# Attention operand stacks built on chip in four row groups, with the softmax maxima as extra score rows

### Which function is being tuned?

```python
def attn(x, qkv_w, qkv_b, proj_w, proj_b):          # 16 heads of 8
    q, k, v = split(x @ qkv_w + qkv_b)
    a = softmax(einsum('bnhd,bmhd->bhnm', q, k) * 8 ** -0.5)
    return einsum('bhnm,bmhd->bnhd', a, v).reshape(b, n, c) @ proj_w + proj_b
def xattn(x, ctx):                                   # ctx: 6404 x 128
    s = einsum('eth,efh->etf', x, ctx)
    return einsum('etf,efh->eth', gelu(s) * s, ctx)
def ffn(x, gate_w, w13, w2):                         # 8 experts, top 2, 1024 tokens
    gate, up = split(einsum('th,eih->tei', x, w13))
    return einsum('tei,ehi->th', silu(gate) * up * combine(x, gate_w), w2)
x = layernorm(x + attn(x))
x = layernorm(x + xattn(x, ctx))
x = layernorm(x + ffn(x))
```

### What does the change do?

The stacks are built on chip. TensorE multiplies x by a weight replicated over four groups of 8 rows (`w_rep`), so that four heads of 32 rows each lie on the 128 partitions; ScalarE copies the result with its bias; VectorE or GpSimd rounds it, and keeps the low part in one group of rows. Operands are now fp32r in two parts. Each head's scores contract over its own 32 rows, at that row group of the array. The maxima are split in two parts by GpSimd, added to the q rows by matmuls in `turn_maxima`, and copied back by ScalarE. The weighted sums run in two halves of 256 queries, each after a pair of scores. The maxima of the second to fourth block of queries in the first unit contract over all 128 rows against `k_head`, keys with the other heads' rows zeroed by ScalarE. Three context chunks are transposed before the steps and ten in them, six of the 16 builds also in them, and GpSimd splits context columns and rows during the steps. The writes of the parts to HBM and all reads of stacks and maxima from there are gone. The diff, cut to its core:

```diff
+def build_of(b):
+
+    if b < 3 * NG:
+        g, r = divmod(b, 3)
+        return (1, g, r) if r < 2 else (0, g, 0)
+    return 0, b - 3 * NG, 1
+
...
+PROLOGUE = {0: ("build", 3), 2: ("build", 4), 4: ("build", 5), 6: ("values", 0), 8: ("context", 0), 9: ("values", 1),
+            11: ("context", 1), 12: ("build", 6), 13: ("context", 2), 15: ("build", 7), 17: ("build", 8), 19: ("build", 9)}
+IN_STEPS = {0: ("build", 10), 1: ("context", 3), 3: ("context", 4), 4: ("context", 5), 5: ("context", 6), 9: ("build", 11),
+            11: ("context", 7), 12: ("context", 8), 13: ("build", 12), 14: ("context", 9), 17: ("context", 10),
+            19: ("build", 13), 20: ("context", 11), 21: ("context", 12), 25: ("build", 14), 29: ("build", 15)}
...
+def turned_maxima_tile(u):
+
+    if u == 0:
+        return FIRST_BUILDS + sum(1 for t in range(SPLIT_AT) if between_max_tiles(t))
+    return tiles_before_step(KB * u) - GH // 2 - 1
...
-        q_stack = sb("q_stack", [P, 2, H, HALF], bf16, att)
-        k_stack = sb("k_stack", [P, H, N], bf16, att)
-        v_strip = sb("v_strip", [P, KB, H, VW], f32, att)
+        q_st = sb("q_st", [P, NG, N], f32r, att)
+        k_st = sb("k_st", [P, NG, N], f32r, att)
+        first_unit = ExitStack()
+        k_head = sb("k_head", [P, GH, N], f32r, first_unit)
...
-            def stack_k(heads, n):
-                sp.wait_ge(stack_set, 2 * n + 1)
-                sp.wait_ge(k_kept, 16 * PARTS)
-                src = kept_k.rearrange("j d h t -> (j d) h t")[:, heads, :].rearrange("r h t -> r (h t)")
-                src = src.unsqueeze(0).broadcast_to([PARTS] + list(src.shape))
-                sp.dma_start(k_stack[0:MROW, heads, :].rearrange("r h t -> r (h t)"), src).then_inc(stacked[n], 16)
-
-            def stack_q(half, heads, n):
-                sp.wait_ge(stack_set, 2 * n + 2 if n < 2 else 5)
-                sp.wait_ge(q_kept[half], 16 * PARTS)
-                for a in range(PARTS):
-                    src = kept_q[half, a][:, heads, :].rearrange("d h t -> d (h t)")
-                    src = src.unsqueeze(0).broadcast_to([PARTS] + list(src.shape))
-                    sp.dma_start(q_stack[PAIRS * a:PAIRS * (a + 1), half, heads, :].rearrange("r h t -> r (h t)"),
...
-            for u in range(UNITS):
-                half, g = divmod(u, NG)
-                sp.wait_ge(m_made, u + 1)
-                for a in range(PARTS):
-                    dst = q_stack[MROW + a:MROW + a + 1, half, GH * g:GH * (g + 1), :]
-                    sp.dma_start(dst.rearrange("o h (b q) -> o (h b) q", q=P), m_parts[:, u % 2, a, :]).then_inc(m_rows, 16)
...
+            def part_stack(b):
+
+                w, g, th = build_of(b)
+                pool.wait_ge(score_done, build_tile(b) + 1)
+                if b == 1:
+                    pool.wait_ge(rows_marked, 1)
+                link(nc.gpsimd.tensor_scalar(high_p[:, :], full[:, b % FULLS, :], low_rows_of[:, w:w + 1], 1.0,
+                                             ALU.mult, ALU.mult))
+                nc.gpsimd.tensor_tensor((q_st, k_st)[w][:, g, halves[th]], full[:, b % FULLS, :], high_p[:, :].bitcast(f32),
+                                        ALU.subtract).then_inc(built_p, 1)
+                pool.wait_ge(built_p, builds_by_pool(b))
+
...
+            def split_max(u):
+
+                pool.wait_ge(vec_free, max_job(UT * (u + 1) - 1) + 1)
+                if u:
+                    pool.wait_ge(score_ready, turned_maxima_tile(u - 1) + 1)
+                whole = neg_max[:, u, :].rearrange("p (b h) -> p b h", h=GH)
+                parts = m_pad[:, :, :].rearrange("p b (h w) -> p b h w", w=VW)
+                link(nc.gpsimd.tensor_copy(parts[:, :, :, 0], whole))
+                nc.gpsimd.tensor_tensor(parts[:, :, :, 1], whole, parts[:, :, :, 0].bitcast(f32), ALU.subtract).then_inc(m_made, 1)
+
+            def split_columns(c):
+
                 _, col, width = context_chunk(c)
                 cols = slice(col, col + width)
-                pool.wait_ge(score_done, c + 1)
+                pool.wait_ge(score_done, context_tile(c) + 1)
                 nc.gpsimd.tensor_copy(ctx_T_hi[:, cols], ctx_T[:, cols]).then_inc(ctx_high, 1)
...
+            part_stack(1)
+            for b in (3, 4, 5):
+                part_stack(b)
+            pool.wait_ge(bias_v_here, 16)
+            pool.wait_ge(constants_set, 4)
+            bias_values(0)
+            bias_values(1)
+            part_stack(6)
+            split_max(0)
+            for b in (7, 8, 9, 10):
+                part_stack(b)
+            split_max(1)
+            part_stack(11)
+            for c in (0, 1, 2):
+                split_columns(c)
+            part_stack(12)
+            split_max(2)
+            for c in (3, 4, 5, 6):
+                split_columns(c)
+            part_stack(13)
+            split_max(3)
+            part_stack(14)
+            for c in (7, 8, 9, 10):
+                split_columns(c)
+            split_max(4)
+            part_stack(15)
+            pool.wait_ge(x_here[0], 16)
+            pool.wait_ge(x_here[1], 16)
+            pool.wait_ge(proj_here, 32)
+            nc.gpsimd.tensor_tensor(pre_norm[:, :, :], x_rows[:, :, :],
+                                    bias_p[:, :].unsqueeze(1).broadcast_to([P, TB, C]), ALU.add).then_inc(pre_bias, 1)
+            for c in (11, 12):
+                split_columns(c)
+            for c in (0, 1):
+                split_rows(c)
+            split_max(5)
+            for c in range(2, 7):
+                split_rows(c)
+            split_max(6)
+            for c in range(7, CTX_CHUNKS):
+                split_rows(c)
+            split_max(7)
 
             for k in range(XA):
...
+            def take_build(b):
+
+                w, g, _ = build_of(b)
+                if b >= FULLS:
+                    if b - FULLS in (0, 2):
+                        sc.wait_ge(built_v, (b - FULLS) // 2 + 1)
+                    else:
+                        sc.wait_ge(built_p, builds_by_pool(b - FULLS))
+                bank = tile()
+                nc.scalar.activation(full[:, b % FULLS, :], bank, ACT.Identity, bias=bias_col[:, g, w:w + 1]).then_inc(score_done, 1)
+
...
+            def take_maxima(u):
+
+                half, g = divmod(u, NG)
+                nc.scalar.copy(q_st[:, g, halves[half]], tile()).then_inc(score_done, 1)
...
+            for b in range(FIRST_BUILDS):
+                take_build(b)
+            sc.wait_ge(heads_marked, 1)
+            sc.wait_ge(built_v, 1)
+            sc.wait_ge(built_p, 1)
+            for t in range(UT + LEAD):
+                if t == SPLIT_AT:
+                    take_maxima(0)
+                take_between(between_max_tiles(t))
+                if t < GH:
+                    nc.scalar.activation(k_head[:, t, :], k_st[:, 0, :].bitcast(f32), ACT.Copy, scale=head_rows[:, t:t + 1]).then_inc(k_head_set, 1)
...
                 for hh in range(GH):
-                    i = CTX_CHUNKS + GH * n + hh
-                    sc.wait_ge(score_ready, i + 1)
+                    bank = tile()
                     if n >= 2 and hh == 0:
                         sc.wait_ge(pv_done, n - 1)
-                    nc.scalar.activation(probs[:, n % 2, hh, :], score_bank(i), ACT.Exp, scale=SCALE).then_inc(score_done, 1)
+                    nc.scalar.activation(probs[:, n % 2, hh, :], bank, ACT.Exp, scale=SCALE).then_inc(score_done, 1)
+                    if hh == 1:
+                        take_between(between_scores(n))
+                        if kb == KB - 1 and u + 1 < UNITS:
+                            take_maxima(u + 1)
                 if n and n % KB == 0:
...
+            def tile():
+
+                i = tiles[0]
+                tiles[0] += 1
+                if i == FOUR_FROM + 3:
+                    pe.wait_ge(vec_free, last_max_job)
+                elif i >= 3:
+                    pe.wait_ge(score_done, i - 2 if i < FOUR_FROM + 3 else i - 3)
+                return score_bank(i)
+
...
+            def build(b):
+
+                w, g, th = build_of(b)
+                if b < 2:
+                    pe.wait_ge(x_T_half[b], 1)
+                    pe.wait_ge(w_spread, b + 1)
+                if b == 2:
+                    pe.wait_ge(w_spread, 2)
+                mm(tile(), w_rep[:, w, GH * g:GH * (g + 1), :, :].rearrange("p h r d -> p (h r d)"), x_T[:, halves[th]],
+                   start=True, stop=True).then_inc(score_ready, 1)
...
             def max_tile(t):
 
-                _, h, tb = max_tile_of(t)
-                half, b = divmod(tb, HB)
+                u, g, hh, half, b = max_tile_of(t)
+                if t == 0:
+                    pe.wait_ge(built_v, 2)
+                if t % UT == 0:
+                    pe.wait_ge(built_p, 1 if u == 0 else builds_by_pool(3 * u + 2 if u < NG else 2 * NG + u))
+                rows = slice(ROWS * hh, ROWS * (hh + 1))
+                at = HALF * half + P * b
                 slot = vec_slot()
```

(207 more changed lines are left out.)

305 lines of the change are left out of this document (120 added, 185 removed).

### Where does the old version spend its time?

The page is one execution under the profiler, slowest core; times in us unless marked ns, Lnnn a source line. Parts: engine busy times, 40 slices in busy tenths (PEclk is TensorE's granted clock), DMA queues, the critical chain, the costliest instruction groups (busy, mean ns, idle before and its releaser), DMA issues.

```text
span 532.6 us, 6690 instructions
## 1 busy us (share of the span) xinstructions
PE 446.6 (84%) x2331; PEld 260.1 (49%) x2331; DVE 374.1 (70%) x652; ACT 301.4 (57%) x543; POOL 133.8 (25%) x121
## 2 busy tenths in 40 slices
PE   6408100599999999999999989999999899999993
PEld 4303000122232323233234867887877776888883
DVE  3509300788888888888743989777897984868756
ACT  1502000177777777777799758887778676242220
POOL 9526200300000009100001954444433443000000
PEclk8858755599999999999999999999999999999998
DMA  4471221000000000000002300200000000000000
GB/s 158 114 197 62 91 78 81 12 1 2 1 1 2 1 1 2 1 1 2 2 2 61 98 0 2 79 1 1 1 1 1 1 0 2 1 0 2 1 20 20
DMA packets 9297, 14.67 MB, mean 28 GB/s; under 512 B 2501, under 2 KB 6857, under 8 KB 8977
## 3 DMA queue, kind: packets, MB, share of 16 engines
q1 hardware_dynamic: 9265, 14.26, 8.7%
HBM read 12.07 MB, written 2.10 MB: 27 GB/s over the span
## 4 chain that ended last, share of the span: by engine, by line
PE 66%; DVE 16%; issue 10%; DMA 5%; ACT 2%; SPq 1%; POOL 0%; DVEq 0%; ACTq 0%; POOLq 0%
PE psum L654 11%; PE psum L643 10%; PE psum L614 9%; DVE neg_max L918 6%; PE psum L833 5%; PE psum L733 3%; PE psum L734 3%; PE psum L746 3%; PE psum L735 3%; PE psum L747 3%; PE psum L748 3%; PE psum L818 3%; DMA q_stack<-kept_q 3%; PE psum L820 3%; PE psum L819 3%
## 5 line engine op out<-in xcount | busy, mean ns | idle before, releaser
L918 DVE TENSOR_REDUCE neg_max<-psum 128x1 f32<-128x1024 f32 x128 | 150.0, 1217 | 34.8 <-PE psum L614 34.1
L496 ACT ACTIVATE probs<-psum 128x512 f32<-128x512 f32 x256 | 138.4, 599 | 49.4 <-PE psum L643 48.2
L614 PE MATMUL psum<-k_stack,q_stack 128*128 128x512 bf16 x256 | 79.9, 397 | 24.5 <-DMA q_stack<-kept_q 17.1
L1120 DVE TENSOR_TENSOR hid<-gelu,psum 128x512 f32<-128x512 f32 (+1 forms) x102 | 69.1, 685 | 27.1 <-ACT gelu L522 22.7
L446 POOL TENSOR_TENSOR hid_lo<-hid,hid_hi 128x512 fp32r<-128x512 f32 (+1 forms) x51 | 66.5, 1304 | 82.5 <-ACT hid_hi L506 82.1
L643 PE MATMUL psum<-q_stack,k_stack 128*128 128x512 bf16 x256 | 86.4, 383 | 0.3 <-ACT probs L496 0.3
L506 ACT CAST hid_hi<-hid 128x512 fp32r<-128x512 f32 (+1 forms) x102 | 62.9, 616 | 18.8 <-DVE hid L1120 17.6
L522 ACT ACTIVATE gelu<-psum 128x512 f32<-128x512 f32 (+1 forms) x102 | 61.1, 599 | 16.8 <-PE psum L735 16.1
L654 PE MATMUL psum<-probs,v_strip 128*32 128x512 f32 x512 | 68.2, 605 | 0.2
L643 PEld LDWEIGHTS psum<-q_stack,k_stack 128*128 128x128 bf16 x256 | 20.8, 98 | 69.5 <-ACT probs L496 53.5
L614 PEld LDWEIGHTS psum<-k_stack,q_stack 128*128 128x128 bf16 x256 | 22.5, 99 | 59.4 <-DMA q_stack<-kept_q 17.3
(11 more groups left out here) (147 smaller groups left out, 642.4 us busy)
## 6 DMA issues: line engine op xcount, KB each, us to landing
ctx_rows<-in_ctx SPq DMA_DIRECT2D x5, 640.0 KB, 15.8
k_stack<-kept_k SPq DMA_DIRECT2D x1, 1728.0 KB
q_stack<-kept_q SPq DMA_DIRECT2D x3, 384.0 KB
w_rows<-in_L_ffn_w_weight SPq DMA_DIRECT2D x1, 1024.0 KB, 5.6
q_stack<-kept_q SPq DMA_DIRECT2D x3, 288.0 KB
kept_k<-k_parts SPq DMA_DIRECT2D x3, 256.0 KB, 2.9
kept_q<-q_parts SPq DMA_DIRECT2D x6, 128.0 KB, 5.8
k_stack<-kept_k SPq DMA_DIRECT2D x1, 576.0 KB
```

Source lines behind the costliest of these rows:

```text
L496: nc.scalar.activation(probs[:, n % 2, hh, :], score_bank(i), ACT.Exp, scale=SCALE).then_inc(score_done, 1)
L614: last = mm(slot[:, HALF * n:HALF * (n + 1)], q_stack[:, half, h, P * b:P * (b + 1)], k_stack[:, h, HALF * n:HALF * (n + 1)], start=True, ...
L918: V.tensor_reduce(neg_max[:, u, i:i + 1], slot, axis=AX.X, op=ALU.max, negate=True).then_inc(vec_free, 1)
L1120: V.tensor_tensor(hid[0:rows, k % 3, :], gelu[0:rows, k % 2, :], cross_bank(k)[0:rows, :], ALU.mult).then_inc(xa_hid, 1)
```

### How long did it take before?

| what | before |
|---|---|
| time, median of 3 | 534.47 us |
| profiled execution, span | 532.6 us |
| first score matmul starts | 103.82 us |
| attention steps, 103.8 to 284.9 us | PE 179.17, DVE 145.88, ACT 138.76, POOL 15.07 us busy, PEclk 1.00 |
| cross part, 284.9 to 459.0 us | PE 168.27, DVE 139.56, ACT 130.39, POOL 77.83 us busy |
| experts and end, 459.0 to 532.6 us | PE 65.28, DVE 52.37, ACT 18.91 us busy |
| 60 to 80 us | PE, DVE, ACT and POOL 0.00 us busy, DMA 77 and 81 GB/s |

### What happened to the run time?

Faster: a run takes 10.7% less time than it did.

The kernel takes 477.56 us (median of 4 runs, 476.13 to 478.86) against 534.47 us before (4 runs on record, 534.36 to 535.09); the ratio is 0.8933, with a 95% interval from 0.8907 to 0.8959. The profiled execution of after spans 474.6 us, against 532.6 us.

What follows compares the result with a forecast made beforehand. The stacks' round trip through HBM was taken to bound the kernel up to the first score, TensorE the steps; 534.5 - 58 (up to first score) - 10 (steps) - 2 (rest) = 464 us, range 446 to 490 us.

Steps and rivals of the forecast that it cites:

- the stretch up to the first score: Before the attention steps: without the stacks' HBM round trip, the first score comes at 46 us instead of 103.82, 58 us gained.
- The prologue: Up to the first score: first stacks ready by 16 us, 20 maximum tiles 23 us, builds, maxima's split and turning 7 us.
- The steps: The 64 attention steps: 2.83 us falls to about 2.45 us in 54 with maxima; about 171 us in all, 10 gained.
- added work: In the attention steps: six builds, ten context chunks and seven turned maxima cost near 13 us, against 20 us gained.
- Scores in different row groups: In the attention steps: scores of different row groups run side by side, taking 0.4 us off a step of eight.
- The rest: Cross part and experts: left about as they are, without GpSimd's splits in the cross part, perhaps 2 us shorter.
- The strongest case named for a slower kernel: In the steps: no row-group overlap, fp32r at half pace, eight matmuls 3.5 instead of 1.76 us; about 585 us; slower 0.03.

### Why the forecast of 464 us came close, and which of its steps missed

**The main cause.** The kernel became 57 us faster because q and k no longer go to HBM and back before they are multiplied. With the old kernel left as it was, but for the writes and reads of the stacks, which were left out (its results are then meaningless), it took 476.5 us in one run, against 535.6 us with them and 477.6 us for the change. Its first score came at 45.8 us instead of 103.8 us, and the attention steps and all behind them took what they took before. In the kernel before, that round trip is 15.01 us of waiting for the first q stack and 38.65 us in which all four compute engines stand still while the other heads' stacks arrive. The forecast named this cause and gave it 58 us for the stretch up to the first score. The change gained 65.8 us there and lost 8.9 us in the steps, so in the total what it does beyond leaving out the round trip came to nothing.

**The prologue: right mechanism, 8 us too small.** The forecast put 7 us on top of the 20 reductions, for builds, the split of the maxima and their turning. The first tile started at 14.2 us instead of 16 us, and from there to the first score it took 23.8 us instead of 30 us, only 1 us more than 20 reductions. In the chain that is 2.45 us at the start, 13 reductions in a row without a gap at 1.14 us each, beside which builds and splits run, and 6.5 us on TensorE, three builds with 3.0 us together among them. The first score does not wait for the last reductions.

**The masked keys: a term that the forecast lacked.** Its sum has no term for TensorE's clock. The kernel before had shown 0.66 and 0.50 from 20 to 40 us, while TensorE waited (the clock is the last but two number):

```profile
20.00:30.00 10.00, 1.12 (x8) 0.84 (x8) 2.28 (x9) 2.46 (x6) 8.95 (x10) 0.66 0.59 161
30.00:40.00 10.00, 1.13 (x3) 0.43 (x4) 0.06 (x1) 0.00 (x0) 0.19 (x1) 0.50 0.61 165
```

In the change the clock is 1.00 up to the first score, and it needs the masked keys for that, by which 12 maximum tiles of the first unit contract over 128 rows: with these tiles on 32 rows each, the granted clock was 0.50 from 25 to 45 us, though TensorE was busy for 19.73 of those 20 us, and the kernel took 485.9 us.

**The steps: the sign was wrong.** The forecast had a step fall from 2.83 to 2.45 us, which it priced at 20 us, less 13 us of added work; it wrote 10 us gained, where its own terms leave 7 us. The steps grew by 8.9 us. Scores in different row groups do run side by side, as it said: two take 0.50 us together, and with all of them forced into one row group a step at full clock took about 3.4 us instead of 2.69 us. The Trainium skill says in "TensorE: Matmul & The Clock Gate", Part 3, on packing small matmuls, that tiles in distinct row groups start about 4 ns apart; the trace agrees, with two scores and a tile started within 0.01 us. Two things kept a step at 2.69 us:

- In one half of each step the maximum tile is of a head whose score is still in the array. It starts 0.33 us after the score instead of beside it, and the half takes 1.45 instead of 1.24 us. With the order of heads changed so that this never happens, a step took 2.48 us and the kernel 467.5 us. This is the size of what was missing to the forecast's 2.45 us.
- The weighted sums in halves take 2 x 0.57 = 1.14 us of TensorE instead of 0.99 us. They pay for themselves all the same: in one piece they left four scores in a row, the last of which waited for a PSUM bank that ScalarE had not emptied, a step of 2.84 us. That kernel took 517.2 us; 8.5 us of the difference arose in the first 42 steps and 31.2 us in the others, where the clock fell too.

The added work was undersized too. Six builds at 1.06 us and ten context chunks at 0.59 us are 12.3 us, on the engine that bounds the steps; by the lengths of the steps that hold them the turning of seven units' maxima takes 0.82 us in place of 0.62 us, and the attended rows 0.85 us in place of 0.44 us, 1.4 and 2.9 us more. That makes 16.6 us, where the forecast had 13 us, against 54 x 0.14 = 7.6 us saved: +9.0 us, near the 8.9 us measured. The agreement is partly luck: the ten steps without maxima grew about 1 us more than these terms give them, and the others about as much less.

**The rest: nearly as forecast.** From the first cross matmul to the end it took 245.3 us instead of 246.4 us, where 2 us less was forecast.

The errors of the first two stretches partly cancel, 8 us more gained in the prologue than forecast and 19 us less in the steps, so that the total is only 14 us off is in part luck and does not vouch for the terms. The strongest case named for a slower kernel, row groups that do not overlap and fp32r matmuls at half the pace, did not come about: the two matmuls of a tile take 0.46 us in the chain of a longer half, against 0.43 us in the kernel before. The run that forced all into one row group took 588.6 us, near the 585 us that the forecast gave for it, but only by luck: a step cost 0.7 us more where the forecast had 1.7 us, and the clock halved, which it had not.

### What carries over to other kernels?

When engines stand still together early in a kernel, look for data that go to HBM only to change their layout, and price the change by leaving that traffic out of the old kernel: here that single run gave the whole gain. Where small matmuls share the array by row groups, order them so that neighbours never use the same group; the order of heads was worth 10 us of 477 at no cost. Work moved into a stage is added in full if it goes to the engine that bounds the stage, as the builds and transposes did here.

### What did the runs show of the hardware that was not expected?

TensorE's granted clock fell to 0.50 in three kernels while the profile counted it as busy nearly throughout: 50.00 of 50.00 us with all 32-row matmuls in one row group, 19.49 of 20.00 us with the weighted sums in one piece, 19.73 of 20.00 us in the prologue without the masked keys. In the first two it had stood at 1.00 for over 100 us before, with builds and context transposes, which use the full array, among the steps, and it fell after the last of them had started, 8 to 12 us after it in the first and about 40 us after it in the second; the turning of the maxima, also on the full array, went on in both. In the change itself, with 32-row matmuls in the same number but in row groups side by side and the sums in halves, it stayed at 1.00. The Trainium skill says in "TensorE: Matmul & The Clock Gate", Part 1, that a clock gate with two levels follows how busy TensorE has been. The two levels are what the rows show, but the busy time that a profile prints does not tell which of them is granted: a TensorE busy for 50.00 of 50.00 us was at 0.50. In the prologue the one thing changed in TensorE's matmuls was that 12 tiles contract over 32 rows instead of 128. Which property of the work decides was not tried further, and the runs do not separate it for the weighted sums in one piece, where TensorE also waited for banks (17.68 of 20.00 us busy from 150 to 170 us, before the fall).

Behind the weighted sums the second matmul in a row group also comes late. With the sums in one piece, the two matmuls of one tile that start there lie 0.34 us apart:

```profile
148.70 0.49 PE L796 MATMUL psum<-k_st,q_st 32*128 32x512 f32 x1
...
149.04 0.39 PE L796 MATMUL psum<-k_st,q_st 32*128 32x512 f32 x1
```

In the change a score and a tile of the same row group are 0.33 us apart there, and with all in one row group two scores are 0.34 us apart; the third matmul in these row groups follows the second in 0.23 to 0.24 us. So it is not a matter of going from score to tile. In the kernel before, with bf16 operands, both distances are 0.22 to 0.23 us. What makes the difference was not tried.
